# Expert rows fetched by indirect DMA instead of a one-hot matmul in the router

## The edit

x2 is stored to memory, row by row, in each group of the router. The router's one-hot matmuls remain for the table; for the rows themselves they remain in the last group alone, and there for the slots of the first two tiles of expert 0. In the experts GpSimd issues one indirect DMA per slot (128 rows of 1 KB), VectorE transposes the blocks of 32x32, and the SyncE queue moves the blocks to their place through memory. ScalarE makes the high parts of x and of the weights, GpSimd the low parts. The first two tiles of expert 0 are gathered inside the last group.

```diff
+def gather_slots(pool, scratch, d, s, q, at, slots):
+    for r in slots:
+        pool.indirect_dma_start(d["gath"][s][:, r], None, scratch["x2"],
+                                bass.IndirectOffsetOnAxis(ap=d["row_at"][q][:, at + r:at + r + 1], axis=0),
+                                bounds_check=B * T - 1).then_inc(d[f"gathered{s}"], 16)
+def turn_tile(dve, d, s, n):
+    src = d["gath"][s][:, 0:n].rearrange("p b (j s) -> p j b s", s=SQ)
+    dst = d["turned"][:].rearrange("p (j b s) -> p j b s", b=SPT, s=SQ)[:, :, 0:n]
+    return dve.transpose(dst, src)
+def move_tile(sp, scratch, d, n, s):
+    moved = d[f"x_moved{s}"]
+    dram = scratch["turned_rows"][s]
+    sp.dma_start(dram.rearrange("p j n -> p (j n)"), d["turned"][:]).then_inc(moved, 16)
+    wait(sp, moved, X_MOVED * n + 16)
+    for j in range(P // SQ):
...
+        sp.dma_start(dst, src).then_inc(moved, 16)
...
 # router, SyncE
-            def store_rows(g):
...
+            def store_x2(g):
+                wait(sp, norm_done, GB * (g + 1))
+                sp.dma_start(x2_dram[:, bass.ds(g * GB, GB)], x2[:]).then_inc(x2_stored, 16)
...
+            store_table(NG - 2)
             sp.wait_ge(meta_stored, 16 * (NG - 1))
+            by_batch, gates = table_rows(scratch, FIRST_BATCHES)
+            sp.dma_start(d["meta_in"][0][0:FIRST_BATCHES, 0, :], by_batch[:, 0, 0:CAP]).then_inc(d["first_meta"], 16)
+            for k in range(2):
+                sp.wait_ge(d["x_turned"], k + 1)
+                move_tile(sp, scratch, d, 0, k)
 # router, GpSimd, last group
+            def first_gathers(t):
+                if 3 <= t <= 6:
+                    if t == 3:
+                        pool.wait_ge(x2_stored, 16 * NG)
+                        pool.wait_ge(d["first_row_at"], 2)
+                    n = (t - 3) // 2
+                    two = range(0, 2) if t % 2 else range(2, 4)
+                    gather_slots(pool, scratch, d, n, 0, n * SPT, two)
...
+            low_parts(NG - 1, first_gathers)
 # router, VectorE, last group
+                    splits(g, 1, [3])
+
+                    dve.wait_ge(d["first_meta"], 16)
+                    dve.wait_ge(d["first_row_at"], 1)
+                    dve.tensor_scalar(d["row_at"][0][0:FIRST_BATCHES], d["meta_in"][0][0:FIRST_BATCHES, 0],
+                                      w["first_row"][0:FIRST_BATCHES, 0:1], None, ALU.add).then_inc(d["first_row_at"], 1)
+                    splits(g, 1, [4, 5, 6])
+                    dve.wait_ge(d["gathered0"], 16 * SPT)
+                    turn_tile(dve, d, 0, SPT).then_inc(d["x_turned"], 1)
+                    splits(g, 1, [7])
 # router, TensorE
-            def gather(g):
+            def table(g):
                 wait(pe, onehot_ready, g + 1)
-                wait(pe, part2_ready, g + 1)
-                for n in range(PIECES):
-                    c, b = n // GB, n % GB
-                    hot = onehot[:, b * E:(b + 1) * E, :].rearrange("p e s -> p (e s)")
-                    for part in range(3):
-                        pe.matmul(bank_of(n), x2_part[part][:, b, c * P:(c + 1) * P], hot, start=(part == 0),
-                                  stop=(part == 2))
                 wait(pe, meta_w_ready, g + 1)
+                wait(pe, meta_copied, g)
                 for b in range(GB):
...
+            def gather_last():
+                pe.wait_ge(onehot_ready, NG)
+                pe.wait_ge(part_made, 4)
+                for c in range(CC):
+                    for b in range(GB):
+                        n = (c * GB + b) * 2 * SPT
+                        for part in range(3):
+                            last = pe.matmul(last_ps[:, n:n + 2 * SPT], x2_part[part][:, b, c * P:(c + 1) * P], hot(b, 2 * SPT),
+                                             start=(part == 0), stop=(part == 2))
+                last.then_inc(table_done, 1)
 # experts, SyncE
+                        if not (last and q == 1 and j >= TPE - 2):
+                            move(*two_after(i, q, j))
 # experts, GpSimd
             def split_w1(e, q):
-                wait(pool, w_in, 32 * e)
-
-                wait_apart(pool, tile_done, HC * TPE * (e - 1), passed_pool)
-                pool.tensor_copy(w1_hi[q][:], w1_raw[:]).then_inc(w_hi_done, 1)
                 wait(pool, w_hi_done, 2 * e - 1)
                 pool.tensor_tensor(w1_lo[q][:], w1_raw[:], w1_hi[q][:].bitcast(F32), ALU.subtract).then_inc(w_ready, 1)
 
             def split_w2(e, q):
-
-                wait_apart(pool, out_done, (e - 1) * CAP, passed_pool)
-                pool.tensor_copy(w2_hi[q], w2_raw[:]).then_inc(w_hi_done, 1)
                 wait(pool, w_hi_done, 2 * e)
                 pool.tensor_tensor(w2_lo[q], w2_raw[:], w2_hi[q].bitcast(F32), ALU.subtract).then_inc(w_ready, 1)
+            def gather(i, q, j):
+                k, s = (2 * i + q) * TPE + j, (q * TPE + j) % 2
+                if j == 0 or isinstance(k, int) and k == 2:
+                    wait_apart(pool, meta_ready, 2 * i + q + 1, passed_pool)
+                wait_apart(pool, x_ready, k - 1, passed_pool)
+                gather_slots(pool, scratch, d, s, q, j * SPT, range(slots_of(j)))
...
                         if not (first and q == 0 and j == 0):
-                            split_x(2 * i + q, j, q)
+                            split_x(2 * i + q, j, q, first and q == 0 and j == 1)
+                        if not (last and q == 1 and j >= TPE - 2):
+                            gather(*two_after(i, q, j))
                         if j == 1 and not (last and q == 1):
                             split_w1(2 * i + q + 1, 1 - q)
                         if j == 2 and not (last and q == 1):
                             split_w2(2 * i + q + 1, 1 - q)
                         if not (first and q == 0 and j < 2):
                             scatter(*two_before(i, q, j))
 # experts, ScalarE
+            def x_high(i, q, j):
+                n, s = at_buffer(i, q, j)
+                wait_apart(act, x_moved[s], X_MOVED * (n + 1), passed_act)
+                for c in range(CC):
+                    act.copy(columns(x_hi[s], c, slots_of(j)), columns_read(d, s, c, slots_of(j))).then_inc(x_hi_done, 1)
+            def w1_high(e, q):
+                wait_apart(act, w_in, 32 * e, passed_act)
+                act.copy(w1_hi[q][:], w1_raw[:]).then_inc(w_hi_done, 1)
+            def w2_high(e, q):
+                wait_apart(act, out_done, (e - 1) * CAP, passed_act)
+                act.copy(w2_hi[q], w2_raw[:]).then_inc(w_hi_done, 1)
...
                             if t == 1 and not (first and q == 0 and j < 2):
                                 scale(*two_before(i, q, j))
+                            if t == 3 and not (first and q == 0 and j == 0) and not (last and q == 1 and j == TPE - 1):
+                                x_high(*one_after(i, q, j))
+                        if j == 1 and not (last and q == 1):
+                            w1_high(2 * i + q + 1, 1 - q)
+                        if j == 2 and not (last and q == 1):
+                            w2_high(2 * i + q + 1, 1 - q)
 # experts, VectorE
-                        splits(2 * i + q, j, q)
-                        if j == 0:
-                            meta_of(i, q)
-                        if not (first and q == 0 and j == 0):
+                        at_start = first and q == 0 and j == 0
+                        splits(i, j, q, range(4))
+                        if at_start:
+                            meta_of(0, 0)
+                        elif not (last and q == 1 and j >= TPE - 2):
+                            turn_next(*two_after(i, q, j))
+                        splits(i, j, q, range(4, HC))
+                        if at_start:
+                            turn_next(0, 0, 2)
+                        if j == 2 and not (last and q == 1):
+                            meta_of(*((i, 1) if q == 0 else (i + 1, 0)))
+                        if not at_start:
                             add_bias(*one_before(i, q, j))
```

More of the change, by code:

```diff
@@ L741, in _, with table_rows @@
             turn(TURNS_B - 1, quarter(TURNS_B - 1))
+SPT = 4
+RELU_D = 4
+X_MOVED = 16 * (1 + P // SQ)
+FIRST_BATCHES = B - GB
+def table_rows(scratch, b):
+    rows = scratch["meta"].rearrange("(b r) s -> b r s", b=B)
+    gates = bass.AP(scratch["meta"].tensor, SL, [[32 * SL, b], [E * SL, 3], [SL + CAP, E], [1, CAP]])
+    return rows[0:b], gates
+def gather_slots(pool, scratch, d, s, q, at, slots):
[3 more added lines that the diff above has]
+                                bounds_check=B * T - 1).then_inc(d[f"gathered{s}"], 16)
@@ L744, in phase_router, with columns, columns_read, last_columns @@
+def columns(x, c, n):
+    return x[:, c, 0:n * B].rearrange("p (s i b) -> p i s b", s=n, b=SQ)
+def columns_read(d, s, c, n):
+    x = d["gath"][s][:].rearrange("p b c -> p (b c)").rearrange("p (c i s b) -> p c i s b", c=CC, i=P // SQ, s=SPT)
+    return x[:, c, :, 0:n]
+def last_columns(x):
```

(195 more changed lines are left out.)

106 lines of the change are left out of this document (50 added, 56 removed).

## The computation

```python
# _L0_ffn_ref(x = layernorm(h)); 8 experts, top 2, capacity = int(126 / 8 * 1.25) = 19
h = relu(x @ rW1 + rb1); h = relu(h @ rW2 + rb2)            # router, hidden size 1024
scales = softmax(h @ rW3 + rb3)
topk_scales, topk_experts = top_k(scales, 2)
# position of each (token, choice) within its expert and batch, by a cumulative sum
keep = pos < capacity
dispatched[e, b, pos] = x[b, t]                             # the gather: (8, 128, 19, 256)
hh = relu(einsum('ebnc,ech->ebnh', dispatched, eW1) + eb1)
eout = einsum('ebnh,ehc->ebnc', hh, eW2) + eb2
out = sum over the two choices of topk_scales * eout at (e, b, pos)
```

## The kernel as it stood

| what | value |
|---|---|
| median of three runs | 3112.48 us |
| the profiled execution | 3112.01 us, its span 3110.2 us |
| PE, DVE, ACT, POOL busy over the span | 97%, 66%, 34%, 40% |
| router, 300 to 2220 us: PE busy, granted clock | 1898.74 of 1920 us, 0.99 |
| handover, 2220 to 2254 us: PE busy, granted clock | 16.03 of 34 us, 0.62 |
| experts, 2300 to 3100 us: PE, DVE, ACT, POOL busy | 798.49, 637.50, 250.40, 530.76 of 800 us |
| table store, table load: issue to landing | 5.3 us, 8.7 and 8.8 us |

### One profiled run, no edit

One profiled execution on the slowest core, in us unless ns is written; L12 is line 12 of the kernel. 1 busy time (PEld: TensorE's weight loads), 2 busy tenths in 40 slices (PEclk: granted clock), 3 DMA queues, 4 the chain that ended last, 5 costly groups with the idle time before them and its releaser, 6 DMA issues. The chain is left out here.

```text
span 3110.2 us, 48178 instructions
## 1 busy us (share of the span) xinstructions
PE 3003.9 (97%) x15899; PEld 2514.8 (81%) x15899; DVE 2066.0 (66%) x4354; ACT 1050.1 (34%) x1932; POOL 1228.8 (40%) x1039
## 2 busy tenths in 40 slices
PE   7868799999999999999999999999799999999998
PEld 7867688888888888888888888888688888888887
DVE  6768666566556556556656656655488779778875
ACT  3664332332332332333233233233233323323322
POOL 3931222222222222222322222222267667666755
PEclk9989899999999999999999999999899999999999
DMA  4658412212111211211221221211223332333132
GB/s 135 170 159 253 170 43 63 65 42 62 58 49 59 54 56 49 65 56 42 62 65 42 62 65 42 62 58 36 77 59 72 85 85 26 82 88 87 21 59 33
DMA packets 272132, 227.25 MB, mean 73 GB/s; under 512 B 86584, under 2 KB 260114, under 8 KB 267970
## 3 DMA queue, kind: packets, MB, share of 16 engines
q1 hardware_dynamic: 245932, 191.15, 20.6%
q0 software_dynamic: 24336, 34.68, 6.9%
q10 hardware_dynamic: 1766, 0.20, 0.0%
HBM read 117.58 MB, written 108.40 MB: 73 GB/s over the span
## 5 line engine op out<-in xcount | busy, mean ns | idle before, releaser
L93 PE MATMUL ps_m<-a_hi,w_hi 128*128 128x512 f32 x2048 | 806.1, 394 | 0.0
L95 PE MATMUL ps_m<-a_hi,w_lo 128*128 128x512 f32 x2048 | 797.6, 389 | 0.0
L94 PE MATMUL ps_m<-a_lo,w_hi 128*128 128x512 f32 x2048 | 797.1, 389 | 0.0
L1057 ACT ACTIVATE relu<-ps_m,rb 128x512 f32<-128x512 f32 x512 | 352.2, 688 | 1188.4 <-PE ps_m L95 1187.7
L1020 POOL CAST a_part<-a_rest 128x512 bf16<-128x512 f32 x256 | 194.2, 759 | 1356.1 <-DVE a_rest L1197 1356.1
L95 PEld LDWEIGHTS ps_m<-a_hi,w_lo 128*128 128x128 f32 x2048 | 384.5, 188 | 80.8
L93 PEld LDWEIGHTS ps_m<-a_hi,w_hi 128*128 128x128 f32 x2048 | 384.7, 188 | 79.3 <-DVE w_lo L906 0.2
L94 PEld LDWEIGHTS ps_m<-a_lo,w_hi 128*128 128x128 f32 x2048 | 384.8, 188 | 77.1
L1194 DVE CAST a_part<-relu 128x512 bf16<-128x512 f32 x256 | 109.2, 427 | 485.2 <-ACT relu L1057 483.5
L1812 PE MATMUL ps_o<-d_w,d_a_hi 128*128 128x512 f32 x1216 | 429.1, 397 | 0.0
L1715 ACT ACTIVATE d_relu<-ps_d,spare 128x512 f32<-128x512 f32 (+1 forms) x320 | 208.4, 665 | 551.6 <-PE ps_d L95 526.9
(11 more groups left out here) (272 smaller groups left out, 4534.2 us busy)
## 6 DMA issues: line engine op xcount, KB each, us to landing
rows_scratch<-rows SPq DMA_DIRECT2D x32, 608.0 KB, 5.9
d_rows<-rows_scratch SPq DMA_DIRECT2D x7, 2432.0 KB, 8.7
w_raw<-in_L_ffn_eW SPq DMA_DIRECT2D x16, 1024.0 KB, 11.1
h_scratch<-xn SPq DMA_DIRECT2D x64, 252.0 KB
result<-c_h SPq DMA_DIRECT2D x32, 504.0 KB
turned_scratch<-c_h SPq DMA_DIRECT2D x31, 512.0 KB, 2.6
xT_raw<-turned_scratch SPq DMA_DIRECT2D x124, 128.0 KB, 2.8
c_h<-h_scratch SPq DMA_DIRECT2D x31, 504.0 KB
```

Source lines behind the costliest of these rows:

```text
L93: pe.matmul(out, w_hi, x_hi, start=start, stop=False)
L94: pe.matmul(out, w_hi, x_lo, start=False, stop=False)
L95: return pe.matmul(out, w_lo, x_hi, start=False, stop=stop)
L1057: act.activation(relu[:, t % RELU], ps_m[t % MM][:, 0:GW], ACT.Relu, bias=bias[:, t:t + 1]).then_inc(relu_done, 1)
```

## On the chip

Run time went up by 1.7%.

The kernel after takes 3168.97 us (median of four runs), the kernel before in the same comparison 3114.77 us: ratio 1.0173, 95% interval 1.0154 to 1.0193. It is 54 us slower. The profiled execution has a span of 3162.3 us against 3110.2.

The account below looks back on a forecast made before the run. TensorE was taken to bound the kernel, in router and experts. From 3112 us, minus 54 for the router's gather, plus 85 for waits in the experts and 10 for the handover, gave 3153; predicted 3150 us, between 3105 and 3185.

Parts of the forecast that it names:

- The router saves 54 us: Router: removing the gather's 24 matmuls, 1.75 us per group, takes 54 us off TensorE's path for 31 of 32 groups.
- GpSimd has room for the gathers: Experts: a 21.4 us step between scatter rounds still holds four gathers per tile besides four scatters, which cost about 6.7 us.
- Two waits in each of seven experts, 5.2 and 6.9 us, 85 us: Experts, turns 1 and 2: GpSimd waits for ScalarE's weight casts, delaying the next tile; 7 x 12.1 = 85 us.
- The handover costs 10 us: Router to experts: the table's way through memory and tile 2's late fetch lengthen the handover, an estimated 10 us net.
- The way to a faster kernel that the prediction named: Experts: unseen slack in GpSimd's queue leaves only gain and handover, 3068 us; chance of faster 0.21.

## Review

### Why the prediction was right in its total and where its steps failed

The change is 54 us slower because ScalarE's cast of the next expert's weights stands behind the last relu of a tile. GpSimd waits for it at the head of its own queue (12.4 and 10.2 us idle in one expert), and the low part of the next tile's x stands behind it. TensorE then waits 4.4 us in one tile and 6.3 us in the next, 69.7 us in all. With these casts moved one tile earlier, and nothing else, the kernel took 3076.2 us, 93 us less than with the change as it was and 37 less than the kernel before. With the late casts put alone into the kernel before, without any gather by indirect DMA, it took 3249.6 us instead of 3113.3.

- **The router saves 54 us.** The forecast took the gather's matmuls out of 31 groups. This held: the last group's logits start 50.4 us earlier, 1.63 us for each of 31 groups. With the same router, two kernels in which only the weights' casts were moved (one tile earlier, or back to GpSimd) show 46.0 and 45.5 us, so the figure is good to some 5 us.
- **GpSimd has room for the gathers.** This held. The forecast priced four gathers like four scatters, 6.7 us. In the trace four gathers take 5.1 us from the first issue to the end of the last, and with the casts given back to GpSimd, which is then busy 595 us of 873, the time was 3077 us.
- **Two waits in each of seven experts, 5.2 and 6.9 us, 85 us.** The forecast had GpSimd released by a cast behind the last relu of a tile, and the next tile's low part behind that. The mechanism was right step by step, as the timelines show; the size was a little large. The waits are 4.4 and 6.3 us; one reason is the low part of x, 3.0 us where the forecast took 3.6. And there are 13, not 14: in expert 0 no earlier tile is scattered behind w1's split. Measured: 69.7 us.
- **The handover costs 10 us.** This step failed. The handover, from the last group's logits to the first matmul of the experts, became 7.1 us shorter (13.9 us for 21.0). The table's way through memory did not hold up the last group, since VectorE made the row numbers without a wait, and the smaller gather (0.80 us for 3.22) shortened the chain to the first tile. The delay came after it: in GpSimd's queue the gather of tile 2, which needs the full table, stands ahead of tile 1's low part. TensorE waited 5.8 us there, so handover and this wait together saved 1.3 us, where the forecast added 10.
- **Left out: what a wait does to TensorE behind it.** The forecast counted a wait at its length alone. Behind each of the 14 waits on GpSimd in the experts (13 for the late casts, one at tile 1) matmuls of 512 columns start about 0.43 us apart instead of 0.23 for a while (behind one of them the granted clock was 0.67 for five us); that cost 1.5 to 2.7 us each time, 26.6 us in all. That the total came out near is partly luck: the forecast put the handover 17 us and the waits 15 us too high, and the slower matmuls, which it did not count, made up for most of that.

So the sum is, from the traces, in us: router -50.4, handover -7.1, waits behind the late casts 69.7, the wait at tile 1 5.8, two gaps without a releaser in the trace 5.9, TensorE's idle time in the experts before -2.3, slower matmuls 27.7, the end behind the last matmul 2.8; in all the 52.1 by which the spans differ. What makes the two gaps and the longer end is not shown; the gaps lie at the start of expert 4, they are 6.3 and 6.7 us there in the two kernels with the casts moved, and 0.6 us in the kernel before. The way to a faster kernel that the prediction named, 3068 us if the weights' low parts delay no tile, is what the moved casts reach to within 8 us, 3076, but by other terms than router -54 and handover +10: in that trace the router saved 46.0 us and the handover 7.9, and the experts took 18.1 us more than before.

### What to carry to other kernels

When work is handed from one engine to another, look at where it lands in the new engine's queue, and at what stands behind the wait for it in the old one. An engine that is busy only 58% of the time, as GpSimd here in the experts (555 of 964 us), can still stop the whole kernel if the one thing that the next tile needs stands behind a wait. Here it was enough to issue the handed-over piece one tile earlier, where its input had already arrived: in the trace of that run ScalarE never waits for a weight's transfer.

### What the runs showed of the hardware

A short wait costs TensorE more than its length. The windows of the kernel after around one wait (from 2590.95 to 2595.38; the third number from the end is the granted clock):

```profile
2590.00:2595.00 5.00, 0.95 (x6) 0.59 (x4) 0.85 (x2) 0.00 (x0) 4.70 (x4) 0.99 0.58 71
2595.00:2600.00 5.00, 4.62 (x14) 3.74 (x15) 0.74 (x2) 0.73 (x2) 3.12 (x4) 0.67 0.16 43
2600.00:2605.00 5.00, 5.00 (x23) 4.09 (x23) 3.58 (x8) 5.00 (x10) 0.55 (x1) 1.00 0.12 38
```

TensorE had been idle for 4.4 us; the clock granted in the five us behind it is 0.67, then 1.00 again. The 14 waits on GpSimd in the experts, of 4.2 to 6.3 us, each cost 1.5 to 2.7 us more behind them. Matmuls of 512 columns start 0.43 us apart at the lower of its two levels, 1.2 GHz, and 0.23 us apart at 2.4 GHz. The Trainium skill, page "TensorE: Matmul & The Clock Gate", section "Wait — 56ns, not 53.3ns?", gives 426.7 ns at 1.2 GHz and 215.7 ns at 2.4 GHz for matmuls of 512 columns back to back. This trace agrees at the lower level; at the upper it shows 0.23 us, a little more.

VectorE's low part of the activations in the experts took 1024 ns on average before, 699 ns after, 790 ns with the casts moved earlier and 882 ns with the casts on GpSimd. With the late casts alone in the kernel before it took 736 ns. What sets it was not tried. TensorE waited for none of it.
